# Two narrow cross attentions: the shift in one fp32r pass, sums of weights over pairs of tiles, a bank each for keys and values, maxima in four parts

## The edit

Maxima: the PSUM tile shrinks to one bank, and a visit's eight bf16 products are made and reduced in four parts of two, each before a half of the values' or keys' projection is followed by the next. Keys and values are projected into a bank each. The negated maximum is split into a high and a low fp32r part in two rows of `nm`, and the shift is added to the scores with an fp32r matmul. VectorE adds the exponentials of the two tiles of a visit, and the sums of the weights are pooled from that one tile. VectorE's part of the context split comes last in its visit.

```diff
         ones = sb("ones_mat", [P, P])
+        onesR = sb("ones_rounded", [P, P], F32R)
...
-        sh = sb("shift", [P, KD, P])
+        nH = sb("neg_max_hi", [P, 8], F32R)
+        nmx = sb("neg_max_all", [P, 8])
+        sh = sb("shift", [P, KD, P], F32R)
         e = sb("e", [P, 2, 2, TOK])
+        es = sb("e_of_both", [P, 2, TOK])
...
         Q = ps("scores", [P, PAIRS, 2, KD, P])
-        M = ps("maxima", [P, 2, HALF])
-        KV = ps("kv", [P, 2, 2 * P])
+        M = ps("maxima", [P, 2, 2 * P])
+        K = ps("k", [P, KD, 2 * P])
+        V = ps("v", [P, 2, HD])
         acc = ps("acc", [P, 2, KD, 2 * SEQ])
...
-                def project_keys(i, c, v, ahead):
+                def project_keys(i, c, v, ahead, chunks=range(KD)):
 
                     if not exists(c, v, ahead):
                         return
                     p, s, o = visit(i, c, v, ahead), slot(c, v, ahead, 2), n_tiles(v, ahead)
-                    pe.wait_ge(c_lo, p + 3)
-                    at_least(pe, v_out, p)
+                    if chunks[0] == 0:
+                        pe.wait_ge(c_lo, p + 3)
+                        at_least(pe, k_out, p * 2)
                     cH, cHL, cL = cX[:, s, 0:o, 0:P], cX[:, s, 0:o, P:2 * P], cL0[:, s, 0:o, :]
-                    for ch in range(KD):
+                    for ch in chunks:
                         cols = slice(ch * P, (ch + 1) * P)
-                        out = KV[:, ch, 0:o * P].rearrange("p (o n) -> p o n", o=o)
+                        out = K[:, ch, 0:o * P].rearrange("p (o n) -> p o n", o=o)
...
-                    last.then_inc(k_projected, 1)
-
-                def project_values(i, c, v, ahead):
+                    if chunks[-1] == KD - 1:
+                        last.then_inc(k_projected, 1)
+
+                def project_values(i, c, v, ahead, tiles):
                     if not exists(c, v, ahead):
                         return
-                    p, s = visit(i, c, v, ahead), slot(c, v, ahead, 2)
-                    pe.wait_ge(k_out, p * 2 + 2)
+                    p, s, n = visit(i, c, v, ahead), slot(c, v, ahead, 2), n_tiles(v, ahead)
+                    if tiles[0] == 0:
+                        at_least(pe, v_out, p)
                     cH, cHL, cL = cX[:, s, :, 0:P], cX[:, s, :, P:2 * P], cL0[:, s, :, :]
                     cols = slice(HD, 2 * HD)
-                    for o in range(n_tiles(v, ahead)):
+                    for o in (o for o in tiles if o < n):
...
-                            last = nc.tensor.matmul(KV[:, o, :], a[:, o, :], y, start=(x == 0), stop=(x == 4))
-                    last.then_inc(v_projected, 1)
-
-                def max_part(i, c, v, ahead, half):
+                            last = nc.tensor.matmul(V[:, o, :], a[:, o, :], y, start=(x == 0), stop=(x == 4))
+                        if o == n - 1:
+                            last.then_inc(v_projected, 1)
+
+                def max_part(i, c, v, ahead, part):
 
                     if not exists(c, v, ahead):
                         return
                     p, k = visit(i, c, v, ahead), (c * VISITS + v + ahead) // VISITS
-                    if half == 0:
+                    if part == 0:
                         pe.wait_ge(kb_ready, p + 1)
                         pe.wait_ge(qb_ready, i * 2 + (k + 1))
-                    use_maxima(i, c, v, f"m{half}")
+                    use_maxima(i, c, v, f"m{part}")
                     width = 2 * P if n_tiles(v, ahead) == 2 else LAST_TILE
-                    for j in range(4):
-                        last = nc.tensor.matmul(M[:, j // 2, j % 2 * 2 * P:j % 2 * 2 * P + width],
-                                                qb[:, k % 2, (half * 4 + j) * P:(half * 4 + j + 1) * P],
-                                                kb[:, (v + ahead) % VISITS, half, 0:width], start=True, stop=True)
+                    for j in range(2):
+                        last = nc.tensor.matmul(M[:, j, 0:width], qb[:, k % 2, (part * 2 + j) * P:(part * 2 + j + 1) * P],
+                                                kb[:, (v + ahead) % VISITS, part // 2, 0:width], start=True, stop=True)
                     last.then_inc(m_full, 1)
 
...
                                                  zc[rows, c % 2, ch, :, :].rearrange("p h q -> p (h q)"), start=True, stop=False)
                             for r in range(PAIRS):
                                 rows = slice(r * 32, (r + 1) * 32)
-                                last = nc.tensor.matmul(Q[0:n, r, o, ch, :], ones[rows, 0:n], sh[rows, ch, :],
+                                last = nc.tensor.matmul(Q[0:n, r, o, ch, :], onesR[rows, 0:n], sh[rows, ch, :],
                                                         start=False, stop=True)
                     last.then_inc(q_full, 1)
 
@@ -1135,10 +1145,16 @@
                                 f, pair_at = slice(r * 32, (r + 1) * 32), (ch * PAIRS + r) * P
                                 nc.tensor.matmul(acc[f, 0, ch, :], vf[keys, s, o, ch * P + r * 32:ch * P + (r + 1) * 32],
                                                  e[keys, k % 2, o, pair_at:pair_at + P], start=False, stop=False)
-                            for r in range(PAIRS):
-                                f, pair_at = slice(r * 32, (r + 1) * 32), (ch * PAIRS + r) * P
-                                last = nc.tensor.matmul(acc[f, 1, ch, :], ones[keys, 0:32], e[keys, k % 2, o, pair_at:pair_at + P],
-                                                        start=False, stop=(v0 == VISITS - 1 and ch == KD - 1))
+                    two = n_tiles(v0) == 2
+                    if two:
+                        pe.wait_ge(added, i * (2 * (VISITS - 1)) + (k // VISITS * (VISITS - 1) + v0 + 1))
+                    keys = slice(0, P if two else LAST_TILE)
+                    for ch in range(KD):
+                        for r in range(PAIRS):
+                            f, pair_at = slice(r * 32, (r + 1) * 32), (ch * PAIRS + r) * P
+                            src = es[:, k % 2, pair_at:pair_at + P] if two else e[keys, k % 2, 0, pair_at:pair_at + P]
+                            last = nc.tensor.matmul(acc[f, 1, ch, :], ones[keys, 0:32], src, start=False,
+                                                    stop=(v0 == VISITS - 1 and ch == KD - 1))
                     last.then_inc(pooled, 1)
...
                             pool_values(i, c, v, 1)
                     if v == 6 and -1 <= c < BATCH - 1:
                         shift_rows(i, c, v)
-                    project_values(i, c, v, 9)
+                    project_values(i, c, v, 9, (0,))
                     max_part(i, c, v, 8, 0)
-                    project_keys(i, c, v, 10)
+                    project_values(i, c, v, 9, (1,))
                     max_part(i, c, v, 8, 1)
+                    project_keys(i, c, v, 10, (0,))
+                    max_part(i, c, v, 8, 2)
+                    project_keys(i, c, v, 10, (1,))
+                    max_part(i, c, v, 8, 3)
...
                     act.wait_ge(k_projected, p + 1)
                     for ch in range(KD):
-                        nc.scalar.activation(kf[:, s, ch, 0:n], KV[:, ch, 0:n], ACT.Identity,
+                        nc.scalar.activation(kf[:, s, ch, 0:n], K[:, ch, 0:n], ACT.Identity,
...
                     act.wait_ge(v_projected, p + 1)
-                    nc.scalar.copy(vf[:, s, 0:o, :], KV[:, 0:o, :]).then_inc(v_out, 1)
+                    nc.scalar.copy(vf[:, s, 0:o, :], V[:, 0:o, :]).then_inc(v_out, 1)
...
-                def max_part(i, c, v, ahead, half):
+                def max_part(i, c, v, ahead, part):
                     if not exists(c, v, ahead):
                         return
-                    dve.wait_ge(m_full, uses(i, c, v, f"m{half}") + 1)
+                    dve.wait_ge(m_full, uses(i, c, v, f"m{part}") + 1)
                     width = 2 * P if n_tiles(v, ahead) == 2 else LAST_TILE
-                    nc.vector.tensor_reduce(mx[:, half * 4:half * 4 + 4, (v + ahead) % VISITS],
-                                            M[:, :, :].rearrange("p x (y n) -> p (x y) n", y=2)[:, :, 0:width],
+                    nc.vector.tensor_reduce(mx[:, part * 2:part * 2 + 2, (v + ahead) % VISITS], M[:, :, 0:width],
                                             AX.X, ALU.max).then_inc(m_free, 1)
 
+                def add_tiles(i, c, v):
+
+                    if n_tiles(v) < 2:
+                        return
+                    s = slot(c, v, 0, 2)
+                    dve.wait_ge(exp_done, tiles_done(i, c, v))
+                    if c * VISITS + v >= 2:
+                        dve.wait_ge(pooled, visit(i, c, v, -1))
+                    nc.vector.tensor_tensor(es[:, s, :], e[:, s, 0, :], e[:, s, 1, :], ALU.add).then_inc(added, 1)
+
                 def max_all(i, c, v):
-                    dve.wait_ge(m_free, uses(i, c, v, "m1") + 1)
```

(33 more changed lines are left out.)

## What the kernel has to compute

```python
def _L2_xattn_ref(x, y, Wq, bq, Wk, bk, Wv, bv, Wo, bo):
    ...
    q = _split_heads(x @ Wq + bq)
    k = _split_heads(y @ Wk + bk)
    v = _split_heads(y @ Wv + bv)
    scale = 1.0 / math.sqrt(D_HEAD)
    scores = jnp.einsum('bhqd,bhkd->bhqk', q, k) * scale
    weights = jax.nn.softmax(scores, axis=-1)
    out = jnp.einsum('bhqk,bhkd->bhqd', weights, v)
    out = out.transpose(0, 2, 1, 3).reshape(x.shape[0], x.shape[1], D_ATT)
    return out @ Wo + bo
```

## The kernel as it stood

| what | before |
|---|---|
| median of three runs | 6056.78 us |
| the profiled execution | 6063.47 us |
| its span | 6061.8 us |
| TensorE busy in the span | 5137.5 us (85%) |
| VectorE busy | 3331.0 us (55%) |
| ScalarE busy | 2513.3 us (41%) |
| first and last scores of the two stages (line 1112) | 3142.9 and 5272.7 us |
| TensorE, VectorE, ScalarE busy from 3200 to 3400 us | 183.58, 89.24, 106.08 us |
| TensorE's granted clock there (1.00 is full) | 0.99 |

### Profiler output for the unedited kernel

One profiled execution on the slowest core, in us unless ns is written; L12 is line 12 of the kernel. 1 busy time (PEld: TensorE's weight loads), 2 busy tenths in 40 slices (PEclk: granted clock), 3 DMA queues, 4 the chain that ended last, 5 costly groups with the idle time before them and its releaser, 6 DMA issues. The chain is left out here.

```text
span 6061.8 us, 130783 instructions
## 1 busy us (share of the span) xinstructions
PE 5137.5 (85%) x50736; PEld 4092.1 (68%) x50736; DVE 3331.0 (55%) x5892; ACT 2513.3 (41%) x4608; POOL 1086.7 (18%) x709
## 2 busy tenths in 40 slices
PE   7999999999644799998789999977898999807999
PEld 4767777776422677776467887856687878706888
DVE  4777777776456444443344444435644444395666
ACT  3545554554212344443335555533355555403333
POOL 2343333333323000000200000012100000002222
PEclk9999999999866899999889999988899999958999
DMA  1111111111000000000011111100111111001111
GB/s 61 42 42 40 42 42 40 41 44 34 11 13 15 35 19 24 25 25 23 18 38 33 34 33 31 35 10 27 44 34 32 33 32 33 15 2 35 47 47 46
DMA packets 116691, 193.45 MB, mean 32 GB/s; under 512 B 13586, under 2 KB 95129, under 8 KB 113178
## 3 DMA queue, kind: packets, MB, share of 16 engines
q1 hardware_dynamic: 112442, 176.22, 9.7%
q0 software_dynamic: 3808, 10.45, 1.0%
HBM read 196.04 MB, written 1.05 MB: 33 GB/s over the span
## 5 line engine op out<-in xcount | busy, mean ns | idle before, releaser
L1247 DVE TENSOR_REDUCE b_max_parts<-b_maxima 128x4 f32<-128x1024 f32 (+1 forms) x448 | 498.2, 1112 | 748.3 <-PE b_maxima L1095 743.6
L540 POOL TENSOR_TENSOR b_e_sum<-b_e_sum,b_e 128x1024 f32<-128x1024 f32 (+1 forms) x176 | 422.3, 2400 | 762.7 <-ACT b_e L742 762.7
L1216 ACT ACTIVATE b_e<-b_scores 128x1024 f32<-128x1024 f32 (+1 forms) x416 | 404.8, 1021 | 322.0 <-PE b_scores L1116 322.0
L841 DVE TENSOR_TENSOR b_eL<-b_e,b_eH 128x1024 fp32r<-128x1024 f32 (+1 forms) x208 | 465.7, 2239 | 124.1 <-ACT b_eH L745 123.1
L742 ACT ACTIVATE b_e<-b_pair 128x1024 f32<-128x1024 f32 (+1 forms) x208 | 213.1, 1025 | 451.0 <-PE b_pair L605 451.0
L1112 PE MATMUL b_scores<-b_q_of_pair,b_keys 32*128 32x128 f32 x6656 | 366.9, 289 | 38.6 <-issue 35.1
L605 PE MATMUL b_pair<-b_qH,b_kHX 128*128 128x512 f32 (+1 forms) x832 | 351.3, 422 | 19.8 <-issue 15.7
L794 DVE TENSOR_REDUCE b_max_parts<-b_pair 128x1 f32<-128x1024 f32 (+1 forms) x256 | 252.3, 988 | 188.0 <-PE b_pair L579 188.0
L1116 PE MATMUL b_scores<-b_shift,b_ones_mat 32*128 32x128 f32 x6656 | 344.8, 277 | 0.0
L1136 PE MATMUL b_acc<-b_e,b_values 128*32 128x128 f32 x6656 | 341.5, 278 | 0.0
L1068 PE MATMUL b_kv<-b_cX,b_w_hi 128*128 128x256 f32 (+1 forms) x896 | 261.7, 303 | 88.8 <-ACT b_values L1202 66.7
(11 more groups left out here) (473 smaller groups left out, 14104.8 us busy)
## 6 DMA issues: line engine op xcount, KB each, us to landing
b_raw<-in_ctx_tiles_dram SPq DMA_DIRECT2D x192, 256.0 KB, 2.8
b_raw<-in_ctx_tiles_dram SPq DMA_DIRECT2D x208, 224.0 KB, 2.5
b_w<-in_l_experts_dram SPq DMA_DIRECT2D x64, 384.0 KB, 3.0
b_ctx_tok<-in_ctok_dram SPq DMA_DIRECT2D x17, 1254.5 KB, 5.4
b_ctx_bf<-in_ctxT_dram POOLq DMA_DIRECT2D x17, 400.2 KB, 4.8
b_w<-in_i_experts_dram SPq DMA_DIRECT2D x17, 384.0 KB, 3.0
b_raw<-in_ctx_tiles_dram SPq DMA_DIRECT2D x32, 128.0 KB, 2.7
b_ctx_bf<-in_ctxT_dram POOLq DMA_DIRECT2D x17, 200.1 KB, 5.5
```

Source lines behind the costliest of these rows:

```text
L540: nc.gpsimd.tensor_tensor(es[0:KT[n], u, :], es[0:KT[n], u, :], e[0:KT[n], s, :], ALU.add).then_inc(es_added, 1)
L841: nc.vector.tensor_tensor(eL[r, s, :], e[r, s, :], eH[r, s, :].bitcast(F32), ALU.subtract).then_inc(eL_ready, 1)
L1216: nc.scalar.activation(e[0:n, s, o, :].rearrange("p (c r n) -> p r c n", c=KD, r=PAIRS), Q[0:n, :, o, :, :], ACT.Exp).then_inc(exp_done, 1)
L1247: nc.vector.tensor_reduce(mx[:, half * 4:half * 4 + 4, (v + ahead) % VISITS], M[:, :, :].rearrange("p x (y n) -> p (x y) n", y=2)[:, :, 0: ...
```

## A guess before measuring

TensorE's own work plus its waits was taken as the bound; savings and one-bank waits summed to near 0 a batch, and a possible 0.5 us in each of 32 batches gave 6040 us, range 5965 to 6100 us.

## Measured

The edit hardly moved the run time (+0.27%).

| what | before | after |
|---|---|---|
| median, 11 runs each | 6061.95 us | 6081.06 us (6066.27 to 6084.36) |
| ratio to before, 95% interval | | 1.0027 (1.0018 to 1.0036) |
| the profiled execution, its span | 6063.47, 6061.8 us | 6079.48, 6077.8 us |
| first stage, first to last scores | 857.2 us | 871.5 us |
| second stage, first to last scores | 866.9 us | 875.5 us |

The account below looks back on a forecast made before the run.

Parts of the forecast that it names:

- That balance: Sum over a batch of seven visits: -0.4, +0.75, -1.6, +0.7 and +0.6 us, together near 0.
- The bound: In both stages TensorE is busy nearly throughout; its own work plus waits put into it set about 7.7 us a visit.
- The savings: Off TensorE in a full visit: weight sums 0.45 us, shift 0.45, wait for ScalarE before the keys 0.28; together 1.2.
- The cycle of one part: One-bank maxima: 0.43 us until the reduction starts, 0.69 reducing 512 columns, 0.06 until TensorE goes on; 1.18 us.
- What three cycles cost a plain visit: Waiting for the one maxima bank: 3 x 0.35, about 1.05 us a visit, more with one-tile keys or values.
- The visits of a batch other than the first: Two plain visits -0.4 us, one-tile keys and values +0.75, one-tile maxima -1.6 (1.5 us shorter), last visit +0.6.
- the 1.48 us wait there grows by 0.7: First visit of a batch: the pooled result delays the reduction, three parts follow instead of one; 0.7 us more.
- less work at the lowered clock after each loop turn: Together with a shift faster than 0.11 us, it may give 0.5 us in each of 32 batches.
- The way named for a slower outcome: A reduction cycle of 1.3 us instead of 1.18: 0.36 us more in six visits of 32 batches, near 6110 us; slower 0.27.

## Afterwards

### Why the prediction was wrong

Forecast were 6040 us, barely faster than before; 6081.06 us came, 0.27% slower. The main cause of the measured outcome: the shift and the added tiles save 5.9 us in each batch of 54.4, and the wait for the one bank of maxima takes it all back (180.0 us of waiting for the reduction instead of 36.1). With the maxima in two banks and two halves again, and the shift and added tiles kept, the kernel took 5898.2 us, 0.9725 of before. With everything as changed it took 6081.06 us, 1.0027 of before (1.0018 to 1.0036). With everything as changed, but the maxima taken over half of the columns, it took 5932.49 us, 0.9779 of before.

That balance was forecast, near 0 us a batch, and away from the loop's turns it came to +0.08 us (54.39 to 54.47). It came so by luck: the first visit of a batch was 1.0 us worse than its term, and other terms together 1.0 us better. What tips it to slower is the loop's turn: of the 23 us by which the two stages grew (857.2 to 871.5 us and 866.9 to 875.5 us), 18 arise there, and a gain was forecast.

- **The bound.** That TensorE's own work plus its waits sets the pace held. Its busy time fell from 5137.5 to 5037.1 us while its wait for the maxima's reduction rose from 36.1 to 180.0 us.
- **The savings, forecast at 1.2 us a visit.** The shift was taken at 0.45 us a visit and the added tile at 0.45. With the shift alone back in fp32 a plain visit went from 7.50 to 8.00 us: 0.50 for the shift. From before to the kernel with the two savings alone it went from 7.90 to 6.98: 0.92 for both, so about 0.42 for the tile. The 0.28 us counted for ScalarE's copy came off the waits as said (66.7 us to none). The 0.45 us for the tile were right by another working than the one written: the sums of the weights fall from four groups of four matmuls to two, not from eight to four, and two groups of 0.22 us are 0.44; half of the 93.9 us in 62 visits would be 0.76.
- **The cycle of one part, forecast at 1.18 us.** The trace has 1.18. With half of the columns reduced it was 0.91 us, and plain visits fell from 7.50 to 6.70 us, three cycles times 0.27. What three cycles cost a plain visit was put at 1.05 us, and that was too much. The kernel with the two savings alone took 6.98 us there and still had the 0.28 us of waiting for ScalarE, so an estimate of the cost is 7.50 - 6.70 = 0.80 us.
- **The visits of a batch other than the first.** Forecast were -0.4 us for the two plain ones together (1.05 - 1.2, twice, gives -0.3), +0.75 for one-tile keys and values, -1.6 for one-tile maxima, +0.6 for the last. They came to -0.80, -0.29 + 0.40 = +0.11, -1.52 and +0.54. So the plain visits and those with one-tile keys or values together came out 1.0 us better than forecast, and the rest held. In the +0.54 stands a wait of the last visit for the added tile, 32 times, 18.6 us.
- **The step that failed: the first visit of a batch, "the 1.48 us wait there grows by 0.7".** For the whole visit +0.7 us stood in the sum. The visit grew from 8.53 to 10.27 us, by 1.7. The wait itself went from 1.34 us to 2.77 us, and behind it the granted clock was 0.50 for 2.7 us: the keys' projection and the part between its halves ran at 1.2 GHz. The sum had the queue on VectorE but not the clock behind a longer wait. With the pooled result taken in steps over four visits instead of all in the first, the first visit took 7.07 us at a clock of 1.00 and the kernel 6040.1 us, 0.9958 of before.
- **The second step that failed: "less work at the lowered clock after each loop turn", counted as a gain.** With a faster shift it was to give 0.5 us in each of 32 batches, the 16 us that made the forecast faster than before. The shift gave 0.05 us a plain visit more than its term; the turn lost. The loop jumps back ten times in the two stages. Visits behind a jump grew by 3.2 us in the mean (11.1 to 14.3), the ones ahead of it by 0.9 (10.6 to 11.5). That is 41 us over ten jumps, of which 23 are the 2.3 us that these two visits grew by elsewhere too. The other 18 belong to the turn. TensorE's clock was lowered for longer, not for less: from 5 us ahead of a jump's first scores to 3 us into the visit after, it stood at 0.50 for 12.6 us in the mean, and for 7.2 before. And TensorE stands for issue a second time behind a jump: 14.5 us in ten jumps against 2.5 before. With the shift back in fp32 that second stall was gone at all ten.
- **What the second stall waits for** is named by no semaphore, and no run was made for it. The trace's DMA packets point at the program's own instructions. In each of the 45 second stalls of these kernels one packet of 16 KB of the queue "q8 instruction" lands 1.2 to 1.5 us before the stall ends, and one lands 1.7 to 1.9 us before the end of each first stall. Within a stage the second stall of a kernel stands before the same matmul each time. In the changed kernel that is the 8th score product behind the jump in the second stage (stalls of 1.53 to 2.39 us) and the 12th in the first (0.86 to 1.16 us). So it seems that TensorE, with the faster shift, only reaches sooner what comes no sooner. Where in the code the packets' bounds fall moves with the number of instructions as well, and the runs don't part the two.
- **The way named for a slower outcome**, a cycle of 1.3 us, did not come about.

The Trainium skill, TensorEngine Tiling (Array Packing), section PSUM Bottleneck, says that "Tiling speeds up TensorE but not PSUM evacuation". No run here changes the tiling: the shift lay on four row strips before and after, and it was the fp32r pass that made it faster. As to the evacuation the trace agrees: VectorE took 1.23 us for 1024 columns of maxima before and 0.69 for each 512 after, and with TensorE's other work less, this bound the visit.

The short waits did not lower the clock: with nine waits of 0.14 to 0.28 us, one of 0.79 and one of 0.56 us, the granted clock stayed at 1.00 over 39.2 us. The Trainium skill, TensorE: Matmul & The Clock Gate, section A second HAM failure mode: psum-queue depth-cycling, tells of a kernel whose clock swung when it cycled through PSUM with micro-idles; this trace differs, and here the measurement decides.

### What to carry to other kernels

A producer with one bank pays for a part the whole round: its own fill, the start of the reader, the reader's work and the release (here 0.43 + 0.69 + 0.06 us). It runs free only if its other work between two parts fills that round (0.6 us did not). Cutting the same work into more parts for the one bank multiplies the rounds (here four a visit). Before a freed-up engine is counted as a gain, look for the visit in which its partner has a block of other work (here 3.6 us of pooled results once a batch): there every further handover queues, and here TensorE came back from a wait of 2.77 us at half the clock.

### What the runs showed of the hardware

- A group of four fp32 score matmuls and four shift matmuls, on four row strips, begins every 0.45 us with the shift in fp32 and every 0.33 to 0.34 us with it in fp32r (the first of a visit takes 0.55 and 0.39 us). A plain visit has four such pairs and became 0.50 us shorter.
- In the first visits away from a jump, the kernel before has 20 waits of 1.24 to 1.48 us for the reduction, and the granted clock was 1.00 in the 2.5 us behind 19 of them. The changed kernel has 18 waits of 2.65 to 2.86 us there, and the clock was 0.50 to 0.77 in the mean behind all 18. With half of the columns reduced the 18 waits were 2.39 to 2.59 us, and the clock fell behind 14.
- At a loop's turn TensorE stood for issue for 2.9 to 4.0 us in all the kernels, and in those with the fp32r shift a second time, for 0.45 to 2.4 us, within 4 us of the turn's first matmul. The second stall came with either arrangement of the maxima. In the kernels with the fp32 shift it was there at five of ten jumps (0.37 to 0.66 us, before the change) or at none.
